# The loads of the seven-chunk role are released after thirty unread products in place of sixty

**Profile.** One profiled execution on the slowest core, in us unless ns is written; L12 is line 12 of the kernel. 1 busy time (PEld: TensorE's weight loads), 2 busy tenths in 40 slices (PEclk: granted clock), 3 DMA queues, 4 the chain that ended last, 5 costly groups with the idle time before them and its releaser, 6 DMA issues.

```text
span 872.4 us, 14254 instructions; the slowest of 8 cores (866.3 to 872.4 us)
## 1 busy us (share of the span) xinstructions
PE 818.3 (94%) x5379; PEld 413.0 (47%) x5379; DVE 307.9 (35%) x703; ACT 289.4 (33%) x611; POOL 142.9 (16%) x209
## 2 busy tenths in 40 slices
PE   3679999999999999999999999989899999999994
PEld 1224444544555555545555545444444444445551
DVE  1002221111035544554455444454455530011235
ACT  0011211111135545655466545454201221122334
POOL 0540000000102222212121302122011120000124
PEclk9899999999999999999999999999999999999997
DMA  2599995500742044504260504207949439004126
GB/s 29 81 171 168 174 195 97 98 0 1 160 82 49 2 98 91 103 3 98 50 131 15 112 35 97 98 1 154 240 97 210 74 68 215 8 1 97 49 97 193
DMA packets 16059, 81.59 MB, mean 94 GB/s; under 512 B 1904, under 2 KB 2800, under 8 KB 9328
## 3 DMA queue, kind: packets, MB, share of 16 engines
q0 software_dynamic: 12672, 65.90, 41.0%
q1 hardware_dynamic: 3168, 14.44, 5.0%
q10 hardware_dynamic: 144, 0.26, 0.1%
HBM read 139.15 MB, written 7.34 MB: 168 GB/s over the span
## 4 chain that ended last, share of the span: by engine, by line
PE 89%; DMA 3%; issue 3%; ACT 1%; DVE 1%; POOL 1%; DVEq 0%; ACTq 0%; POOLq 0%
PE p L254 58%; PE no L254 20%; PE st L254 4%; PE aw L254 3%; PE tb L254 3%; DMA xfp_b<-xt_pre 3%; POOL xfp_b L308 1%; POOL ws_b L308 0%; POOL x_b L1291 0%; ACT sqd_b L301 0%; DVE vr_b L295 0%; ACT rr_b L298 0%; ACT ofm_b L298 0%; ACT vr_b L304 0%; DVEq L1448 0%
## 5 line engine op out<-in xcount | busy, mean ns | idle before, releaser
L254 PE MATMUL p<-s_b,xfm_b 128*128 128x512 bf16 x896 | 202.5, 379 | 0.0
L254 PEld LDWEIGHTS p<-s_b,xfm_b 128*128 128x128 bf16 x896 | 86.4, 98 | 97.5
L254 PE MATMUL p<-x2fm_b,s_b 128*128 128x384 bf16 (+1 forms) x384 | 72.4, 343 | 0.0
L254 PE MATMUL p<-s_b,ofm_b 128*128 128x512 bf16 x272 | 64.8, 393 | 5.9 <-ACT ofm_b L298 5.9
L591 POOL TENSOR_TENSOR ng_b<-ng_b,gt_b 128x512 f32<-128x512 f32 x28 | 35.5, 1268 | 129.2 <-ACT gt_b L298 93.9
L254 PE MATMUL p<-xfm_b,wq_b 128*128 128x512 bf16 (+1 forms) x256 | 52.6, 360 | 0.8 <-issue 0.8
L254 PEld LDWEIGHTS p<-x2fm_b,s_b 128*128 128x128 bf16 x384 | 36.2, 97 | 30.4 <-issue 0.8
L254 PE MATMUL p<-xfm_b,wk_b 128*128 128x512 bf16 (+1 forms) x256 | 50.2, 353 | 0.0
L621 POOL TENSOR_SCALAR dg_b<-cbs,psf_b 128x128 bf16<-128x128 bf16 x48 | 28.4, 601 | 125.3 <-DVE psf_b L274 70.6
L254 PEld LDWEIGHTS p<-s_b,ofm_b 128*128 128x128 bf16 x272 | 26.7, 101 | 37.7 <-issue 10.5
L254 PE MATMUL no<-s_b,ofm_b 128*128 128x512 bf16 x176 | 39.9, 379 | 0.0
(11 more groups left out here) (185 smaller groups left out, 1174.9 us busy)
## 6 DMA issues: line engine op xcount, KB each, us to landing
s_b<-w1p POOLq DMA_DIRECT2D x10, 1024.0 KB, 12.5
s_b<-wvp POOLq DMA_DIRECT2D x8, 1024.0 KB, 14.1
s_b<-wgp POOLq DMA_DIRECT2D x8, 1024.0 KB, 9.7
s_b<-wop POOLq DMA_DIRECT2D x8, 1024.0 KB, 15.0
x_b<-x_main SPq DMA_DIRECT2D x7, 1024.0 KB, 8.8
y<-x_b SPq DMA_DIRECT2D x12, 512.0 KB, 3.6
xpre_b<-x_pre POOLq DMA_DIRECT2D x9, 512.0 KB, 71.0
wq_b<-wqp POOLq DMA_DIRECT2D x4, 1024.0 KB, 8.9
```

Of the source, the lines that this page charges most:

```text
L254: return t.matmul(out, lhsT, rhs, start=start, stop=stop, is_transpose=tp, skip_group_check=skip)
```

**Starting point.**

| | us |
|---|---|
| median of 3 runs | 871.93 (871.8 to 873.3) |
| profiled execution, its own time | 873.99 |
| span of its slowest core, core 5 (role b) | 872.4 |
| even cores 0, 2, 4, 6 (role a) | 869.5, 869.9, 872.0, 870.5 |
| odd cores 1, 3, 5, 7 (role b) | 868.0, 866.3, 872.4, 866.7 |
| TensorE busy on core 5 | 818.3 (94%) |
| VectorE, ScalarE, GpSimd busy on core 5 | 307.9, 289.4, 142.9 |

**Reference program.**

```python
x = _layernorm(x + attn(x))      # 16 heads, slots of 64, values of 128
x = _layernorm(x + ffn(x))       # 8 experts of rank 64, softmax mixed

# attn: q, k, v, s, g are products of x with Wq, Wk, Wv, Ws, Wg
s = clip(x @ Ws, -32, 32)
z = cumlogsumexp(s, over time)
g_t, p_t = exp(z[t-1] - z[t]), exp(s - z)
# two scans over time with decay g_t and weight p_t: first keys, whose
# result goes through a softmax, then values; then RMS norm, gate, @ Wo
# ffn
h = relu(x @ W1 + b1); alpha = softmax(h @ W2 + b2)
out = sum_k alpha_k * U_k (V_k x)
```

**Modification.** The run of unread products in role b has 30 members in place of 60. The token that releases GpSimd's loads comes from the 30th. Role a is untouched, as is everything behind that release.

```diff
     if NPF:
 
-        for i in range(60):
-            t_go = mm(ST[:, :], vr[0].ap(0, 128), vr[0].ap(0, 512), True, True, [z], inc=(i == 59))
+        for i in range(30):
+            t_go = mm(ST[:, :], vr[0].ap(0, 128), vr[0].ap(0, 512), True, True, [z], inc=(i == 29))
         P.wait("gpsimd", [t_go])
```

**Estimate beforehand.** Role a was taken to bound the kernel, core 4 ending at 872.0 to 873.0 us. 872.4 - 0.4 plus about half a microsecond of contention was read as no change: 871.9 us, range 870.4 to 873.6.

**Effect.** About level: a run takes 0.23% less time than it did.

The kernel with thirty products takes 870.31 us (median of 17 runs) against 872.08 us for the kernel before in the same comparison: a ratio of 0.9977, interval 0.9971 to 0.9984. That is 0.23% faster, small and clear of the spread. In some executions the cores of one die run at a lower clock and the time is longer; ratios, means and counts of executions leave these out.

A forecast was written before the change was run, and what follows sets the result against it.

The forecast's parts named there:

- role a bounds the kernel: Whole kernel, slowest of eight cores: a gain in role b alone shows only down to what role a takes, 872.0 us.
- role a's end: End of role a, core 4: program kept, other core's traffic 6.4 us sooner, so it ends at 872.0 to 873.0 us.
- 872.0 for role a: Span of core 4, the longest of role a in the profile: 872.0 us, beside 872.4 for core 5 of role b.
- The sum of the prediction: Slowest core of the kernel: 872.4 - 0.4, plus about half a microsecond of contention, taken as no change within the spread.
- no change: Kernel time: within 0.2% of the kernel before, chance 0.70; faster by over 0.2% 0.14, slower by over 0.2% 0.16.
- The cost at the start: Role a, from 24.4 us on, sharing memory while core 4's second x tile is read: 0 to 1 us new waiting.
- the head: Start of role b, wholly on the chain: 30 quick products go, 6.4 us, of which role b keeps about 6.

**Why the prediction was wrong.**

The main cause of the measured gain: the two cores of a pair used to write their last rows of y at the same time. Releasing role b's loads 7.3 us sooner (mean of its four cores) made role b end 10 us sooner, so role a now stores alone. Its 384 KB stores land in 4.7 us in place of 8.1 on core 4, and in 4.6 to 5.2 in place of 5.9 to 6.3 on the other even cores. The slowest core of role a fell from 870.8 us to 868.8 on average, and the kernel from 872.08 us to 870.31. The 870.8 comes from a later comparison, in which the kernel before took 872.71 us, so up to 0.6 of these 2.0 us may lie between the comparisons. Two runs show it from both sides. With sixty products and role b's last stores left out, role a's slowest core took 868.9 us. With thirty products and 10.4 us of idle products put back late in role b, role a was at 870.75 again and the kernel at 872.46, beside 872.71 for the kernel before.

**Right: role a bounds the kernel, and the gain of role b doesn't count by itself.** The forecast was that role b's loss of time shows only down to what role a takes. Role b fell from 867.8 us to 857.9 in the mean, ten microseconds, and the kernel lost 1.8.

**Wrong: role a's end was taken as fixed from below.** The step said that role a keeps its program, and that all that reaches it is the other core's traffic, sooner and at a cost of 0 to 1 us, so it ends at 872.0 to 873.0 us. It looked at the start, where the loads move, and asked what they would collide with. It never asked what had been colliding at the end. The rows for that were there. Core 4 stored at 239 GB/s from 860 to 865 us beside its partner's 252, and its span ended 10.0 us after its last VectorE operation. When one of two cores that finish together is moved forward, the other's last transfers get cheaper; that term was put at nothing, and it measured 2.3 us (8.46 to 6.11 in the mean of the four even cores, profiled executions).

**Wrong in a smaller way: 872.0 for role a was one core of one execution.** Over 25 executions of the kernel before the slowest role a core averages 870.8 us. Its highest is 871.7. Core 4's 872.0 came from the longest time between its last VectorE operation and its end, 10.0 us against 7.7 to 8.4 on the other even cores. The sum of the prediction, 872.4 - 0.4 and half a microsecond of contention, is 872.5 us and adds up spans, while the time is some 1.8 us over the longest span. The forecast of 871.9 us is not this sum but the median before, by way of "no change"; that a span taken too high stood in for the missing 1.8 us was luck.

**The cost at the start: right in kind and size.** The estimate was 0 to 1 us of new waiting in role a. Its last VectorE operation ends 0.3 us later in the mean (862.0 to 862.3). With one product in place of thirty, and the loads another 7.4 us sooner, role a loses 3 to 4 us at the start, while its last stores land as fast as with thirty. The kernel then takes 874.2 us, 0.2% more than before. So the number of products sets two collisions, one at the start and one at the end. Three numbers were run, 60, 30 and 1; no run shows where the best one lies.

**Role b's gain: the head was right, the rest was missed.** The 6.4 us of thirty quick products were forecast, and the first x load is issued 7.3 us sooner in the mean. Following the same VectorE instructions through both traces, role b is 7.3 us ahead at about 150 us, 7.0 at 410, 10.5 at 640 and 10.5 at the end (means of four cores). The 3.5 us gained between 410 and 640 have two parts. TensorE had stood still with nothing to wait for in the profile ("issue") for 1.2 to 3.1 us in all, 2.0 in the mean, and doesn't any more. And the granted clock of role b had stood at half (1.2 GHz in place of 2.4) in stretches of 3.4 us: two of them on core 1, one on core 3, three on core 5 and one on core 7, from 500 to 640 us. After, each core has one there. As an estimate, a stretch in which TensorE is busy costs half its length, 1.7 us, so the three that went are worth 1.3 us in the mean, and both parts together 3.3 of the 3.5 us. On core 5 one of them began at 504.3 us, 0.8 us after a stall of 2.3 had ended, and across the two role b's lead grew by 4.2 us. Core 5 of the kernel before, a stretch behind that stall:

```profile
505.00:510.00 5.00, 5.00 (x18) 2.00 (x17) 2.94 (x8) 1.72 (x4) 0.00 (x0) 0.73 0.00 0
```

(columns: sum, busy PE, PEld, DVE, ACT, POOL, clock, DMA share, GB/s). The stalls came back (0.8 to 3.7 us) when 34 idle products were put in at 150 us. These moved role b back beside role a and also restored the number of instructions ahead of the stalls, and the stalls stand at the same count of recorded products in both kernels. Which of the two brings them on is not shown. None of this reached the kernel's time, because role b no longer sets it.

The page "HBM Reference" of the Trainium skill, in its section Specifications, says that the two cores of a pair share one domain's bandwidth, and gives about 358 GB/s as a core's share with both streaming and about 425 for one alone. The trace agrees in direction: core 4 stored at 364 GB/s alone and at 239 beside its partner's 252. With both storing this is less than the share that the page gives, and the measurement decides. Core 4's pair was the slowest; the four profiled pairs of the kernel before together reached 491 to 639 GB/s from 860 to 865 us.

One more thing stays open: with role b's last stores left out, role a's time from the last VectorE operation to the end was 6.7 us in the mean, not 6.1, although its stores landed as fast. No run here tells what the 0.6 us are.

**What to carry to other kernels.**

Where cores share memory and end together, look at the last few microseconds of each: compare how long the same store takes to land on all of them, and what the partner moves in that stretch. A change that moves one core's work sooner can do two things: start a new collision where the work now begins, and end an old one that it leaves. Price both. And take the bound of a many-core kernel from the spans of many executions, since one execution named core 5 as the slowest where role a was the slowest in 22 of 25.

**What the hardware showed unexpectedly.**

- A 384 KB store took 4.7 us to land with the partner core silent and 8.1 us with both storing (core 4); the core's rate from 860 to 865 us was 364 against 239 GB/s. On the other even cores the store took 4.6 to 5.2 against 5.9 to 6.3 us.
- TensorE of role b stood still with nothing to wait for in the profile, for up to 2.4 us at a time. Twelve profiled cores of role b had 60 or 64 idle products ahead of their middle (the kernel before, the same without role b's last stores, and thirty with 34 more at 150 us). All twelve had such stalls, always before the 2,563rd or 3,295th recorded product, and the product behind began 1.3 to 1.6 us after a packet of the instruction queue had ended. Of the eight cores with 30 idle products none had one from 280 to 520 us. With one product they stayed away on three cores, and one core had one of 1.1 us, at another place.
- On core 5 of the kernel before the granted clock fell to half for 3.4 us, 0.8 us after a stall of TensorE of 2.3 us had ended.
- Taking away a deliberate delay altogether made the kernel slower, 874.2 us against 872.71 with all of it; half of it gave 870.31 against 872.08. The delay protects the partner's first loads: 209 GB/s against 167 from 20 to 30 us on core 4.
